# Layer 1's norms by chunk, low-rank products behind the tile loop, weight rounding in the attention loop, ScalarE rows in layer 3

## The diff under test

The context rows get their statistics in VectorE's steps of the tile loop of `experts(0)`, and their scaling behind it. The low-rank products move from `l1_after` to the end of that tile loop, where VectorE adds them straight out of PSUM. `x` is normed chunk by chunk as gathered results arrive, with one combined power for the two norms, and `l1_inputs` is gone; its mask rows and the scaling of `l1q` move into `experts(0)`, its loads into `load_att3`. The weights are rounded in ten steps of `attention_l1`'s loop. Layer 2's norm takes the same new form by chunks. In layer 3's first attention ScalarE writes the normed rows that GpSimd wrote, and in its second the powers and row scalings come four blocks at a time.

```diff
                         gp.wait_ge(s_rs, b + 1)
                         if rms is not None:
-                            gp.tensor_scalar(less_mean[:, one], mean, rstd[:, b, 1:2], -1.0, ALU.mult, ALU.mult)\
+                            gp.tensor_scalar(less_mean[:, b, :], rstd[:, b, :], mean, -1.0, ALU.mult, ALU.mult)\
                                 .then_inc(s_lm, 1)
-                        gp.tensor_scalar(xn[:, b, :], x[:, b, :], mean, rstd[:, b, 0:1], ALU.subtract, ALU.mult)
+                        else:
+                            gp.tensor_scalar(xn[:, b, :], x[:, b, :], mean, rstd[:, b, 0:1], ALU.subtract, ALU.mult)
...
                     def rms_norm(b):
                         s.wait_ge(s_lm, b + 1)
-                        s.activation(rms[:, b, :], x[:, b, :], ACT.Identity, scale=rstd[:, b, 1:2],
-                                     bias=less_mean[:, b:b + 1])
+                        for i, rows_of in enumerate((xn, rms)):
+                            s.activation(rows_of[:, b, :], x[:, b, :], ACT.Identity, scale=rstd[:, b, i:i + 1],
...
+            w = (winT, wout)[i // 5]
+            if i % 5 == 0:
                 ch.link(v.tensor_reduce(tiny[:, 48:52], w, AX_X, ALU.max, apply_absolute_value=True))
                 scales(v, ch, 48, 4, 127.0)
-                for g in range(4):
-                    quantise(v, ch, w[:, g, :], w[:, g, :], tiny[:, 52 + g:53 + g], tiny[:, 48 + g:49 + g],
-                             -128.0, 127.0)
+            else:
+                g = i % 5 - 1
+                quantise(v, ch, w[:, g, :], w[:, g, :], tiny[:, 52 + g:53 + g], tiny[:, 48 + g:49 + g], -128.0, 127.0)
...
+            normed, times, plus = {0: (v_tok, 1.0 + EPS, EPS * EPS), 2: (xn, 1.0, EPS), 3: (None, 0, 0)}[layer]
...
+                    def root(c):
+                        cols = slice(c * TPC, (c + 1) * TPC)
+                        g.wait_ge(s_var, c + 1)
+                        g.tensor_tensor(rstd[:, cols, 0], rstd[:, cols, 1], stat[:, 5, cols], ALU.pow).then_inc(s_root, 1)
+
                     for j in range(nt):
                         fetch(j)
+                        if layer == 0 and j == GROUP - 1:
+                            g.memset(mask16[:, :, P:2 * P], 0.0)
+                        if layer == 0 and j == 2 * GROUP:
+                            g.wait_ge(s_w["att"], 16 * 5)
+                            g.tensor_scalar(l1q, l1q, 1.0 / 64, None, ALU.mult)
+                        if layer == 0 and j == nt - 3:
+                            g.wait_ge(s_cv, 1)
+                            g.tensor_tensor(ctx_rstd[:, 0, :], ctx_rstd[:, 1, :], stat[:, 5, :], ALU.pow).then_inc(s_cr, 1)
                     g.wait_ge(s_st, 16 * (nt // GROUP))
                     for c in range(NC):
                         for k in range(choices):
                             for b in range(c * TPC, (c + 1) * TPC):
-                                if layer == 0 and b == NB // 2:
-                                    norm_c.gpsimd(g)
-                                if layer == 2 and k == 1 and c >= 2 and b % TPC == 2:
-                                    norm_x.power(g, c - 2)
+                                if layer != 3 and k == choices - 1 and c >= 2 and b % TPC == 2:
+                                    root(c - 2)
                                 fetch_back(k, b)
-                    if layer == 2:
-                        norm_x.power(g, 2)
-                        norm_x.power(g, 3)
+                    if layer != 3:
+                        root(NC - 2)
+                        root(NC - 1)
...
+                    if layer == 0:
+                        for m, name in enumerate(("l2_a1", "l2_a3", "l2_b2T")):
+                            sp.dma_start(factors_a[m], a[name]).then_inc(s_w["lora"], 16)
+                        for m, name in enumerate(("l2_b1T", "l2_b3T", "l2_a2")):
+                            sp.dma_start(factors_b[m], a[name]).then_inc(s_w["lora"], 16)
...
                     if layer == 0:
+                        pe.wait_ge(s_w["lora"], 16 * 6)
+                        for m in range(3):
+                            for e in range(E):
+                                u = (m * E + e) // 2
+                                if u >= 4 and e % 2 == 0:
+                                    pe.wait_ge(s_lora, u - 3)
+                                o = ps[lora_banks[u % 4]][:, e % 2 * 256:(e % 2 + 1) * 256]
+                                fb = factors_b[m][:, e * 256:(e + 1) * 256]
+                                fa = factors_a[m][:, e * P:(e + 1) * P]
+                                if m < 2:
+                                    ins = pe.matmul(o, fa, fb, start=True, stop=True)
+                                else:
+                                    for h in range(HALVES):
+                                        ins = pe.matmul(o[:, h * P:(h + 1) * P], fb[:, h * P:(h + 1) * P], fa,
+                                                        start=True, stop=True)
+                                if e % 2:
+                                    ins.then_inc(s_prod, 1)
                         for c in range(NC):
                             pe.wait_ge(s_cn, c + 1)
-                            transposes(pe, xn[:], c, c).then_inc(s_ct, 1)
+                            if c >= 2:
+                                pe.wait_ge(s_ce, c - 1)
+                            transposes(pe, ctx_rows, ctx_banks[c % 2], c).then_inc(s_ct, 1)
+                        pe.wait_ge(s_yc, nt)
+                        for c in range(NC):
+                            pe.wait_ge(s_nx, c + 1)
+                            if c >= 2:
+                                pe.wait_ge(s_xe, nt + c - 1)
+                            transposes(pe, normed, x_banks[c % 2], c).then_inc(s_nt, 1)
...
+                    if layer == 0:
+                        s.wait_ge(s_w["ctx"], 16 * 2)
+                        s.activation(mask16[:, :, 0:P], m8[:].bitcast(U8), ACT.Identity, scale=BIG, bias=col["neg_big"])
...
+                        for c in range(NC):
+                            s.wait_ge(s_nt, c + 1)
+                            s.activation(qT[:, c * CH:(c + 1) * CH], ps[x_banks[c % 2]][:], ACT.Identity,
+                                         scale=col["lnl_g"], bias=col["lnl_b"]).then_inc(s_xe, 1)
...
+                        if layer == 0 and j > 0:
+                            context_statistics(j - 1)
+
+                    def context_statistics(b):
+                        if b < NB:
+                            v.bn_stats(block_stats[:, b % TPC, :], ctx_tok[:, b, :]).then_inc(s_cs, 1)
+                        if 0 < b <= NB:
+                            v.wait_ge(s_cs, b)
+                            v.bn_aggr(ctx_moments[:, b - 1, :], block_stats[:, (b - 1) % TPC, :]).then_inc(s_cm, 1)
+                        if b == NB + 1:
+                            v.wait_ge(s_cm, NB)
+                            v.tensor_scalar(ctx_rstd[:, 1, :], ctx_moments[:, :, 1], EPS, None, ALU.add).then_inc(s_cv, 1)
...
-                        v.wait_ge(s_w["ctx"], 16 * 2)
-                        norm_c.centre(v, ch, ctx_tok[:], xn[:])
-                        norm_c.variance(v, ch, 1e-5)
-                        quantise_weights(v, ch)
-                        norm_c.scale(v, ch, xn[:], xn[:], ready=s_cn)
+                        v.wait_ge(s_cr, 1)
+                        for b in range(NB):
+                            ins = v.tensor_scalar(ctx_rows[:, b, :], ctx_tok[:, b, :], ctx_moments[:, b, 0:1],
+                                                  ctx_rstd[:, 0, b:b + 1], ALU.subtract, ALU.mult)
+                            if b % TPC == TPC - 1:
+                                ins.then_inc(s_cn, 1)
+                        v.wait_ge(s_w["b"], 16 * 4)
+                        for u in range(3 * E // 2):
+                            v.wait_ge(s_prod, u + 1)
+                            v.tensor_tensor(lora_at(u), lora_at(u), ps[lora_banks[u % 4]][:], ALU.add).then_inc(s_lora, 1)
...
                     def norm_chunk(c):
 
+                        v.wait_ge(s_done, c + 1)
+                        for b in range(c * TPC, (c + 1) * TPC):
+                            ch.add(v.bn_stats(block_stats[:, b % TPC, :], x[:, b, :]))
+                        ch.wait()
+                        for b in range(c * TPC, (c + 1) * TPC):
+                            ch.add(v.bn_aggr(moments[:, b, :], block_stats[:, b % TPC, :]))
+                        ch.wait()
                         cols = slice(c * TPC, (c + 1) * TPC)
-                        ch.link(v.tensor_reduce(stat[:, 0, cols], part(x, c), AX_X, ALU.add))
-                        ch.link(v.tensor_scalar(stat[:, 0, cols], stat[:, 0, cols], 1.0 / P, None, ALU.mult))
-                        v.tensor_tensor(part(xn, c), part(x, c), chunk_stat(0, c), ALU.subtract)\
-                            .then_inc(norm_x.cent, 1)
-                        v.wait_ge(norm_x.sq, c + 1)
```

(137 more changed lines are left out.)

30 lines of the change are left out of this document (7 added, 23 removed).

## What the kernel has to compute

```python
def _layernorm(x): return (x - mean(x)) / sqrt(var(x) + 1e-05)
# layer 1 attention: x and ctx are normed by row, keys and values come from both
layernorm(x) = (x - mu) * rsqrt(var + EPS) * g + b
# layer 1 feed-forward: the weights are rounded to 8 bits, by the largest value of a row
w_q = clip(round(w * scale), -128.0, 127.0) / scale
# layer 2 experts: each weight has a low-rank addition of rank 16
base = einsum('td,ehd->teh', xf, W); low = einsum('ter,ehr->teh', einsum('td,erd->ter', xf, A), B)
# layer 3: the rows of the second attention and of the experts
_rmsnorm(x, g) = x * rsqrt(mean(x * x) + 1e-6) * g
```

## Baseline

| | before |
|---|---|
| median of three runs | 1371.23 us (1370.11 to 1374.36) |
| the profiled execution's own time | 1369.45 us |
| its span | 1367.6 us, 24042 instructions |
| TensorE busy | 994.0 us (73%) |
| VectorE busy | 792.1 us (58%) |
| GpSimd busy | 622.0 us (45%) |
| ScalarE busy | 579.3 us (42%) |
| mean granted clock of TensorE | 0.837 |

### One profiled run, no edit

The page is one execution under the profiler, slowest core; times in us unless marked ns, Lnnn a source line. Parts: engine busy times, 40 slices in busy tenths (PEclk is TensorE's granted clock), DMA queues, the critical chain, the costliest instruction groups (busy, mean ns, idle before and its releaser), DMA issues. The chain is left out here.

```text
span 1367.6 us, 24042 instructions
## 1 busy us (share of the span) xinstructions
PE 994.0 (73%) x8398; PEld 706.4 (52%) x8398; DVE 792.1 (58%) x1670; ACT 579.3 (42%) x1685; POOL 622.0 (45%) x703
## 2 busy tenths in 40 slices
PE   4898885179999965645996399117967999984491
PEld 2566543067777752543665255104646777753250
DVE  3684625755555595694783555345855666644532
ACT  3454233254444533033552256113544666671260
POOL 4375253443333373032562144554883666660334
PEclk9898788589999956875996599657988999995596
DMA  9100112300000010000001122110000000000122
GB/s 326 49 2 13 32 50 57 110 1 1 2 1 2 1 18 0 27 15 0 1 2 32 73 64 66 49 28 1 2 1 1 2 1 2 1 2 1 48 67 71
DMA packets 36436, 41.85 MB, mean 31 GB/s; under 512 B 3448, under 2 KB 30464, under 8 KB 35504
## 3 DMA queue, kind: packets, MB, share of 16 engines
q1 hardware_dynamic: 31312, 28.84, 6.8%
q0 software_dynamic: 4864, 9.97, 3.2%
q10 hardware_dynamic: 144, 1.50, 0.3%
HBM read 30.34 MB, written 9.96 MB: 29 GB/s over the span
## 5 line engine op out<-in xcount | busy, mean ns | idle before, releaser
L1528 POOL DMA_INDIRECT oT_s<-token_rows,token_of x88 | 86.1, 978 | 171.1 <-POOLq L1263 93.0
L866 ACT ACTIVATE work<-bank 128x1024 f32<-128x1024 f32 x96 | 98.3, 1024 | 130.1 <-PE bank L690 130.1
L781 DVE TENSOR_REDUCE kv<-bank 128x8 f32<-128x1024 f32 x96 | 117.0, 1224 | 58.2 <-PE bank L681 58.2
L305 PE MATMUL bank<-small,xn 128*128 128x128 f32 x144 | 33.8, 410 | 130.6 <-DVE xn L263 53.6
L681 PE MATMUL bank<-kv,qT 32*128 32x512 f32 x384 | 113.7, 716 | 15.5 <-POOL kv L632 15.5
L2085 POOL TENSOR_TENSOR work<-work,tiny 128x512 f32<-128x512 f32 x64 | 66.5, 1041 | 123.8 <-DVE tiny L1991 123.6
L2536 ACT ACTIVATE work<-bank,tiny 128x128 f32<-128x128 f32 x256 | 91.9, 428 | 13.8 <-DVE tiny L2474 13.8
L305 PEld LDWEIGHTS bank<-small,xn 128*128 128x128 f32 x144 | 27.1, 218 | 135.5 <-DVE xn L1732 52.5
L640 POOL TENSOR_TENSOR kv<-kv,small 128x512 f32<-128x512 f32 x48 | 50.1, 1044 | 90.7 <-DVE kv L789 89.7
L2600 POOL TENSOR_TENSOR kv<-arena_b 128x640 f32<-128x640 f32 x32 | 48.7, 1544 | 73.2 <-DVE arena_b L2463 73.2
L690 PE MATMUL bank<-kv 32*128 32x256 f32 x512 | 77.4, 420 | 0.5 <-ACT work L866 0.5
(11 more groups left out here) (383 smaller groups left out, 2828.2 us busy)
## 6 DMA issues: line engine op xcount, KB each, us to landing
sorted_y<-kv SPq DMA_DIRECT2D x22, 256.0 KB, 2.3
arena_a<-in_l_w_dram SPq DMA_DIRECT2D x2, 1024.0 KB, 6.7
work<-in_l_rows_dram SPq DMA_DIRECT2D x1, 2048.0 KB, 8.9
small<-in_small_dram ACTq DMA_DIRECT2D x1, 1468.0 KB, 6.5
oT_s<-token_rows,token_of POOLq DMA_INDIRECT x88, 2.7
two_T<-in_ctxT_dram SPq DMA_DIRECT2D x1, 1024.0 KB, 11.4
arena_a<-in_l_gate_dram SPq DMA_DIRECT2D x1, 1024.0 KB, 9.1
arena_a<-in_l_up_dram SPq DMA_DIRECT2D x1, 1024.0 KB, 11.6
```

What stands on the lines that cost most here:

```text
L305: ins = pe.transpose(ps[bank][:, t * P:(t + 1) * P], src[:, c * TPC + t, :], ident[:])
L781: v.tensor_reduce(at, banks[:, 2 * h:2 * h + 2, :].rearrange("p g (j k) -> p g j k", j=4), AX_X, ALU.max, negate=True).then_inc(s_mx, 1)
L866: s.activation(prob[b % 2][:, h * 1024:(h + 1) * 1024], banks[:, 4:6, :].rearrange("p g k -> p (g k)"), ACT.Exp, scale=scale)\
L1528: g.indirect_dma_start(tile_in[:, j % GROUP, :], None, token_rows[layer], bass.IndirectOffsetOnAxis(ap=token_of[:, j:j + 1], axis=0))\
```

## A guess before measuring

VectorE and GpSimd waits between layer 0's experts and layer 1's attention were taken to set the path there. Gains of 17 + 7 + 6 + 1 less 4 us of costs gave 27 us: 1344 us, between 1329 and 1358 us.

## On the chip

New time over old: 0.986, so faster.

The changed kernel takes 1353.62 us (median of four runs, 1352.23 to 1354.07), the kernel before beside it 1372.8 us (1370.11 to 1374.44): a ratio of 0.986, 95% interval 0.984 to 0.9881. That is 19.2 us faster where 27 us were forecast.

A forecast was written before the change was run, and what follows sets the result against it.

The forecast's parts named there:

- from the last gathered chunk to attention's first product: Between layer 0's experts and layer 1's attention: only the last chunk's norm remains, 9 to 10 us instead of 28.4 us.
- gathers held by low-rank additions: End of layer 0's experts: context scaling and twelve low-rank units can delay the gathers; 1.5 us off an 18.5 us gain.
- statistics in the tile loop: Tile loop of layer 0's experts: VectorE's added statistics cost 1 us.
- the three weight loads in `load_att3`: In load_att3: three DMA issues standing alone there cost 2 us.
- layer 3's first attention: GpSimd loses 814 ns a block; of TensorE's 15.5 us waits on masked keys, 6 us is gained, tail included.
- The low-rank term in `l1_after`: In l1_after: 7 us gained, some 3 us by an earlier end and 4 us by VectorE without GpSimd's long operations beside it.
- Rounding in attention's loop: In attention_l1: rounding the weights on VectorE costs 1 us.
- Layer 2's experts: Layer 2's tail, with its norm by chunks: a gain of 1 us.
- the stretch through layer 0's experts: Layer 0's experts to layer 1's attention: 17 us net from chunk norms; the stretch table lists a forecast of -16 us.
- the slower end that was feared: Whole kernel: delayed attention steps, ScalarE's extra row in layer 3 and gathers held by 15 us, together about 1384 us.
- ten delayed attention steps: In attention_l1, part of the slowest case: rounding on VectorE delays ten steps by some 2 us each.

## Looking back

### Why the forecast had the direction and the largest terms but not their sizes

The main cause of the 19.2 us is that the two full norms between layer 0's experts and layer 1's attention became norms of one chunk at a time: with the full norms put back alone, the kernel took 1363.85 us, a ratio of 0.9949 to the kernel before where the change as a whole has 0.986, and its span was 12.6 us longer. The second cause is that the low-rank products left `l1_after`: putting them back alone made that stage and the next 9.1 us longer, and the span 5.2 us.

The prediction took 9 to 10 us from the last gathered chunk to attention's first product, instead of 28.4 us. That was right and somewhat cautious: it is 7.0 us.

The step that failed is the price of what is added ahead of that chunk. The prediction took off 1.5 us for gathers held by low-rank additions, and 1 us for statistics in the tile loop. The trace shows the last chunk added 9 us later than before: the first gather is 5.6 us late, and the gathers then lose 3.4 us more.

The first part comes mostly from GpSimd's order of issue in the tile loop. The power on the context's variances stands ahead of the last two tile fetches, waits 3.64 us and runs 2.95 us, and the tiles come late. With that power alone moved behind the fetches, the first gather and attention's first product came 4 us earlier and the span was 5.6 us shorter. The prediction looked at VectorE's statistics in the loop, which cost nothing there (sixteen fetches took 28.7 us before and 28.8 us in that run), and had no term for GpSimd's wait. The other 1.6 us are there from the loop's start: the first tile came 4.2 us after its fetch, beside the six loads for the low-rank products, where it was 2.9 us before; with these loads and products put back into `l1_after` it was 2.8 us.

The second part comes from the low-rank additions. The prediction saw that GpSimd waits for the first chunk's variance and that VectorE adds low-rank units until about 248 us (they ended at 250.1 us), but set this against an end of the gathers near 250 us; the last was in fact issued at 252.46 us. The power that waits stands ahead of the eleventh of sixteen gathers, and behind the last low-rank addition still come the chunk's own addition, its statistics and the power itself (1.48 us). So the gathers stood still from 246.44 to 254.07 us, and 2.2 us more at a second power. Before, four powers of the context's norm had stopped them for 5.2 us, which is why the net loss is 3.4 us and not more. With the low-rank products alone taken out of there, the stretch from the first row of layer 0's experts to attention's first product was 5.7 us shorter; with the powers alone put behind all gathers, 3.5 us.

The second term missed is the three weight loads in `load_att3`, forecast at 2 us and measured at 6.5 us. In the kernel before, with no load issued just ahead of them, SyncE issued the three in 2.2 us; behind four other loads it took 6 us, in a stage that all engines wait for. With these loads alone issued at the start of layer 1's attention, the kernel took 1345.4 us, a ratio of 0.9814, and the span was 6.8 us shorter.

The third is layer 3's first attention, forecast at 6 us and measured at 3.3 us. The prediction took the 15.5 us that TensorE waited for GpSimd's masked keys, in the group of its score products over the whole program, for waits in that loop. After the change they are 15.1 us. The views of waits by stretch, here of layer 3's first attention, before and after, say where they lie (us in total, times, longest):

```profile
PE bank L681 <- POOL kv L632: 8.1, 1, 8.1
```

```profile
PE bank L684 <- POOL kv L634: 7.7, 1, 7.7
```

It is one wait at the stage's start, and none in its steps; the rest of the total is one such wait each, of 3.7 and 3.8 us, in the two earlier attentions of this kind. The steps are 4.85 us before, after, and with GpSimd writing the normed rows again as the only change. That run, a single execution, took 1355.93 us, and its stretch was 2.8 us longer by the rows behind the loop. The 814 ns that GpSimd spent on a block were real, and slack.

The low-rank term in `l1_after`, forecast at 7 us, is 9.1 us: GpSimd's last additions ended that stage at about 532.7 us, behind ScalarE's copies at which the prediction looked, and VectorE's operations beside GpSimd were slower as forecast (3.23 us against 2.29 us for one on a whole tensor, and 5 us in all where 4 us were forecast). The Trainium skill, in "SBUF — State Buffer", section "SBUF: two separate sides", says that VectorE and GpSimd share a port pair that is "an exclusive lock, not a bandwidth split", taken also by a VectorE operation with two inputs in on-chip memory against a GpSimd operation that reads it. The trace agrees: the VectorE operation got 0.94 us longer, and GpSimd's addition that ran beside it took 3.31 us instead of 1.25 us, 2.06 us longer, as if the two took turns. With the low-rank work alone put back, the two operations took 3.24 us again.

Rounding in attention's loop was forecast at 1 us and costs nothing in the steps, which are 11.89 us before and after. The attention stretch is 1.5 us longer all the same, in its first blocks: from ScalarE's copy for the second block to that for the third it is 11.6 us instead of 10.0 us. From 14 to 22 us behind attention's first product, where this lies, TensorE's granted clock was 0.84 and then 0.73 (means of 4 us, between 1.2 GHz, which is 0.50, and 2.4 GHz), and 1.00 before. TensorE was busy for 3.5 of the 4 us ahead of that in both. The three runs that changed the context's power, the low-rank products or layer 3's rows have the same loop, and kept 1.00 there and 10.0 us; the other three changed runs had a drop and 11.6 us. So it is not the rounding, nor the clock of 0.50 in attention's first 3 us, which these three had too (0.60 before). What lowered the clock there stays open.

`attention_l3` is 1 us longer. Behind its last block's addition the next stage comes after 4.4 us instead of 3.2 us; a power on four columns stands there (1.01 us, for 0.55 us on one) and the rows of four blocks in one piece (1.28 us, for 0.40 us). Layer 2's experts, forecast at 1 us, gave 2.0 us. No run was made on either.

The gains in the stretch through layer 0's experts (12.2 us) and in layer 3's first attention (3.3 us) were forecast 3.8 and 2.7 us too large, and the loads' cost 4.5 us too small. Two gains came out larger, by 2.1 and 1.0 us, and small costs add 1.9 us: that makes the 9.8 us between 27 us and the 17.2 us by which the profiled spans differ. Of the slower end that was feared, the gathers were held, for 7.6 us and not 15 us; ten delayed attention steps did not come.

### What to carry to other kernels

Before work is put into a queue of an engine that also issues transfers, ask what that queue waits for at that place, and add to the lateness of the thing it waits for everything that stands between it and the next issue. A wait total of a line over the whole program says nothing about a stage; ask for the waits of the stretch, and for the longest one. Loads belong where an engine issues them beside others' work: moved to a stage of their own they cost their issue here, and more so behind other loads.

### What the runs showed of the hardware

A power (TENSOR_TENSOR with `pow`) on GpSimd costs by the column: 0.57 us for one column of 128 rows, 0.72 us for two, 1.03 us for four (once 1.48 us), 2.95 us for sixteen. Combining sixteen into one call thus made one long block of 2.95 us in the queue.

SyncE issued a load of 1 MB in 0.5 us with no load issued just ahead of it, and in about 1.9 us behind four loads of 1.3 MB in all.

While TensorE made low-rank products (16 rows deep) from 236 to 250.2 us, its record, in which the ends of products are modelled, shows it busy for all of 14.20 us, but the granted clock was 0.50, which is 1.2 GHz; it had been 0.91 from 225 to 232 us, at the end of the tile loop. The kernel before shows the same at its low-rank products: busy for 14.34 of 14.40 us, at 0.50. VectorE waited 1.02 us for TensorE ahead of five of its twelve additions in that stretch.
